# Cross-partition reductions through TensorE instead of GpSimd, weight splitting on ScalarE and VectorE, and a narrower copy of the turned probabilities

## The diff under test

The three reductions across partitions leave GpSimd: TensorE turns the column of partial results into a row, VectorE reduces the row and writes the result over a full row, and TensorE turns that back into a column. The multiplication of the weight by its scale is folded into the split: ScalarE writes the scaled high half in three parts, VectorE the low half of each part, and GpSimd's subtraction goes. `PT` and its copy hold 48 columns of each block of 64 instead of all 64. In the first iteration VectorE turns the queries and keys of row 0 later, the load of the fused weight is issued earlier, and TensorE waits for the output weight only where it uses it.

```diff
-        PT = [sb(f"PT{i}", [P, 4, P]) for i in range(2)]
+        PT = [sb(f"PT{i}", [P, 4, 2 * S]) for i in range(2)]
...
+        SUMS = {"weights": (11, 3), "mean": (0, 1), "gamma": (5, 1)}
+        ORDER = list(SUMS)
+        turned = psC[:, 0:P]
+        whole = psC[:, P:2 * P]
+
+        def pe_rows(pe, which):
+
+            at, n = SUMS[which]
+            if k := ORDER.index(which):
+                pe.wait_ge(row_all, k)
+            nc.tensor.transpose(turned[0:n, :], small[:, at:at + n], ident[:]).then_inc(row_mm, 1)
+
+        def pe_columns(pe, which):
+
+            n = SUMS[which][1]
+            pe.wait_ge(row_all, ORDER.index(which) + 1)
+            nc.tensor.transpose(whole[:, 0:n], spread[0:n, :], ident[0:n, 0:n]).then_inc(col_mm, 1)
+
+        def dve_across(dve, which, op):
+
+            n = SUMS[which][1]
+            k = ORDER.index(which)
+            dve.wait_ge(row_mm, k + 1)
+            nc.vector.tensor_reduce(small[0:n, 20:21], turned[0:n, :], AX.X, op).then_inc(row_red, 1)
+            dve.wait_ge(row_red, k + 1)
+            if k > 0:
+                dve.wait_ge(col_mm, k)
+            if op == ALU.max:
+                a = nc.vector.tensor_scalar(spread[0:n, :], turned[0:n, :], small[0:n, 20:21], None, ALU.max)
+            else:
+                a = nc.vector.tensor_scalar(spread[0:n, :], turned[0:n, :], 0.0, small[0:n, 20:21], ALU.mult, ALU.add)
+            a.then_inc(row_all, 1)
...
+                if (s, t) == (-1, 1):
+                    pe.wait_ge(wq_max, 2)
+                    pe_rows(pe, "weights")
+                    pe_columns(pe, "weights")
+                if (s, t) == (0, 4):
+                    pe.wait_ge(s_abs, 1)
+                    pe_rows(pe, "mean")
+                if (s, t) == (0, 6):
+                    pe_columns(pe, "mean")
...
-                    nc.scalar.activation(PT[un % 2][:], psP[:], ACT.Copy).then_inc(p_ev, 1)
+                    nc.scalar.activation(PT[un % 2][:].rearrange("p k (v s) -> p k v s", v=2),
+                                         psP[:].rearrange("p k (v s) -> p k v s", v=2)[:, :, :, 0:S], ACT.Copy).then_inc(p_ev, 1)
...
+                    dve_across(dve, "mean", ALU.add)
+                if (s, t) == (0, 7):
+                    dve.wait_ge(col_mm, 2)
+                    nc.vector.tensor_scalar(small[:, 2:3], whole[:, 0:1], 1.0 / (E * E), None, ALU.mult).then_inc(s_prep, 1)
...
-                if nxt and t == 4:
+                if nxt and cur and t == 4:
...
-                if emb and t == 4:
+                if emb and t == (4 if cur else 5):
...
+                    if not cur:
+                        dve_turn(dve, n, p, 0)
...
-                pool.wait_ge(wq_max, 4)
-                nc.gpsimd.partition_all_reduce(small[:, 17:20], small[:, 11:14], P,
-                                               bass.bass_isa.ReduceOp.max).then_inc(wq_all, 1)
...
-                pool.wait_ge(wq_hi, 1)
-                flat16 = wq16[:].rearrange("p w k n -> p w (k n)")
-                nc.gpsimd.tensor_tensor(flat16[:, 1, :], wq_in, flat16[:, 0, :], ALU.subtract).then_inc(wq_lo, 1)
-                iterations(pool, pool_iteration, mean)
-                pool.wait_ge(g_max, 1)
-                nc.gpsimd.partition_all_reduce(small[:, 6:7], small[:, 5:6], P, bass.bass_isa.ReduceOp.max).then_inc(g_all, 1)
-                pool.wait_ge(g_all, 1)
...
-                act.wait_ge(wq_sc, 7)
-                nc.scalar.activation(wq16[:].rearrange("p w k n -> p w (k n)")[:, 0, :], wq_in, ACT.Copy).then_inc(wq_hi, 1)
+                act.wait_ge(wq_sc, 3)
+                for g in range(3):
+                    nc.scalar.activation(wq16_parts[:, 0, :, g, :], wq_parts[:, :, g, :], ACT.Identity, bias=small[:, 9:10],
+                                         scale=wq_scale[:, g:g + 1]).then_inc(wq_hi, 1)
...
+                dve_across(dve, "weights", ALU.max)
+                dve.wait_ge(col_mm, 1)
+                nc.vector.scalar_tensor_tensor(bound, whole[:, 0:3], BOUND, small[:, 14:17], ALU.mult,
...
-                    nc.vector.tensor_scalar(wq_parts[:, :, g, :], wq_parts[:, :, g, :], scale[:, g:g + 1], None,
-                                            ALU.mult).then_inc(wq_sc, 1)
+                    dve.wait_ge(wq_hi, g + 1)
+                    nc.vector.scalar_tensor_tensor(wq16_parts[:, 1, :, g, :], wq_parts[:, :, g, :], scale[:, g:g + 1],
+                                                   wq16_parts[:, 0, :, g, :], ALU.mult, ALU.subtract).then_inc(wq_lo, 1)
...
-                dve.wait_ge(g_all, 1)
-                nc.vector.reciprocal(small[:, 7:8], small[:, 6:7]).then_inc(g_sc, 1)
-                nc.vector.tensor_scalar(small[:, 8:9], small[:, 6:7], small[:, 2:3], 1.0 / QB, ALU.mult,
+                dve_across(dve, "gamma", ALU.max)
+                dve.wait_ge(col_mm, 3)
+                nc.vector.reciprocal(small[:, 7:8], whole[:, 0:1]).then_inc(g_sc, 1)
...
-                pe.wait_ge(w_o, 16 * 2)
                 iterations(pe, pe_iteration)
+                pe.wait_ge(g_max, 1)
+                pe_rows(pe, "gamma")
+                pe_columns(pe, "gamma")
...
+                sp.dma_start(wq_in.rearrange("p (k n) -> p k n", k=KT), w_qkv.rearrange("(k p) n -> p k n", p=P)).then_inc(w_q, 16)
...
```

More of the change, by code:

```diff
@@ L80, in build @@
         pmax = sb("pmax", [P, ST])
+        spread = sb("spread", [P, P])
         small = sb("small", [P, 48])
@@ L127, in build @@
         unscale = small[:, 22:23]
+        wq_scale = small[:, 45:48]
+        wq_parts = wq_in.rearrange("p (a g d) -> p a g d", g=3, d=D)
+        wq16_parts = wq16[:].rearrange("p w k (a g d) -> p w (k a) g d", g=3, d=D)
         psS = [ctx.enter_context(nc.psum_tensor(f"psS{i}", [P, SLOTS, SP2], F32)) for i in range(2)]
@@ L136, in build @@
         w_tok, w_pos, w_q, w_o, w_ffn_in = sem("w_tok"), sem("w_pos"), sem("w_q"), sem("w_o"), sem("w_ffn_in")
-        wq_max, wq_all, wq_sc = sem("wq_max"), sem("wq_all"), sem("wq_sc")
+        wq_max, wq_sc = sem("wq_max"), sem("wq_sc")
         wq_hi, wq_lo = sem("wq_hi"), sem("wq_lo")
         s_pos, s_abs = sem("s_pos"), sem("s_abs")
-        s_zero, s_one, s_const, s_prep, s_pool0 = sem("s_zero"), sem("s_one"), sem("s_const"), sem("s_prep"), sem("s_pool0")
+        s_zero, s_one, s_const, s_prep = sem("s_zero"), sem("s_one"), sem("s_const"), sem("s_prep")
+        row_mm, row_red, row_all, col_mm = sem("row_mm"), sem("row_red"), sem("row_all"), sem("col_mm")
         ld_x = [sem(f"ld_x{i}") for i in range(2)]
@@ L157, in build @@
         t_mm, t_ev, a_max = sem("t_mm"), sem("t_ev"), sem("a_max")
-        g_max, g_all, g_sc = sem("g_max"), sem("g_all"), sem("g_sc")
+        g_max, g_sc = sem("g_max"), sem("g_sc")
         x_sc, x_cl, x_hi, x_lo = sem("x_sc"), sem("x_cl"), sem("x_hi"), sem("x_lo")
@@ L265, in pe_values @@
                                               vT[up][64 * hu:64 * hu + S, g, :],
-                                              PT[un % 2][64 * hu:64 * hu + S, kk, 64 * v:64 * v + S],
+                                              PT[un % 2][64 * hu:64 * hu + S, kk, S * v:S * v + S],
                                               start=True, stop=True)
@@ L323, in pe_project @@
                 if s == 0:
-                    pe.wait_ge(wq_lo, 1)
+                    pe.wait_ge(wq_lo, 3)
             A_free(pe, s, 3 + 2 * r + ch)
@@ L348, in pe_turn_outputs @@
                 pe.wait_ge(o_sa, after(s, 1, 1))
+                if s == 0:
+                    pe.wait_ge(s_prep, 1)
                 if not (s == 0):
@@ L361, in pe_project_out @@
                 pe.wait_ge(c_ev, after(s, 2, 2))
+                if s == 0:
+                    pe.wait_ge(w_o, 16 * 2)
             elif not last(s):
@@ L728, in _ @@
                                             pattern=[[-1, S]], channel_multiplier=1).then_inc(s_const, 1)
[L730 to L734, removed]
                 pool.wait_ge(s_one, ONES)
                 pool.wait_ge(s_const, 3)
-                pool.wait_ge(wq_max, 4)
-                nc.gpsimd.partition_all_reduce(small[:, 17:20], small[:, 11:14], P,
-                                               bass.bass_isa.ReduceOp.max).then_inc(wq_all, 1)
-                pool.wait_ge(wq_all, 1)
                 pool.wait_ge(w_o, 16 * 2)
                 power1(pool, 0)
-                pool.wait_ge(wq_hi, 1)
-                flat16 = wq16[:].rearrange("p w k n -> p w (k n)")
-                nc.gpsimd.tensor_tensor(flat16[:, 1, :], wq_in, flat16[:, 0, :], ALU.subtract).then_inc(wq_lo, 1)
-                iterations(pool, pool_iteration, mean)
-                pool.wait_ge(g_max, 1)
-                nc.gpsimd.partition_all_reduce(small[:, 6:7], small[:, 5:6], P, bass.bass_isa.ReduceOp.max).then_inc(g_all, 1)
-                pool.wait_ge(g_all, 1)
+                iterations(pool, pool_iteration)
                 def pool_low2(s, b):
@@ L810, in _ @@
                 dve.wait_ge(w_q, 16 * 2)
```

(23 more changed lines are left out.)

## The computation

```python
h = concatenate([patches @ W.T + b + pos_emb, txt], axis=1)      # (128, 48, 256)
n = layernorm(h)
q, k, v = split((n @ W_qkv + b_qkv).reshape(B, 16, 48, 48), 3, axis=-1)
attn = softmax(q @ k.T * scale + causal_mask)
h = h + (attn @ v) @ W_out + b_out
xn = layernorm(layernorm(h), eps=1e-3) * ln_gamma + ln_beta
beta = mean(abs(weight));  w_q = clip(round(weight / (beta + 1e-5)), -1, 1)
gamma = max(abs(xn))                                               # over all images
y = clip(xn * 128 / gamma, -128 + 1e-5, 128 - 1e-5) @ w_q
h = h + y * (gamma * beta / 128)
```

## Where the time went without the edit

| what | value |
|---|---|
| median of 3 runs | 709.69 us (707.75 to 712.31) |
| the profiled execution's own time, its span | 704.63 us, 702.8 us |
| busy PE, DVE, ACT, POOL | 82%, 76%, 50%, 44% of the span |
| iterations after the second: 102 to 580 us | PE busy 437.49 of 478.00 us, DVE 399.18, ACT 264.00, granted clock 0.99 |
| 17 to 26 us | PE 2.86 of 9.00 us, POOL 0.76, granted clock 0.69 |
| 50 to 62.5 us | PE 4.21 of 12.50 us, DVE 3.88, POOL 1.65, granted clock 0.76 |
| VectorE has scaled the weights, the bias and the ones | at 21.6 us |
| TensorE's whole idle time put down to the `PT` copy | 1.8 us |

### Its profile

The page is one execution under the profiler, slowest core; times in us unless marked ns, Lnnn a source line. Parts: engine busy times, 40 slices in busy tenths (PEclk is TensorE's granted clock), DMA queues, the critical chain, the costliest instruction groups (busy, mean ns, idle before and its releaser), DMA issues.

```text
span 702.8 us, 23927 instructions
## 1 busy us (share of the span) xinstructions
PE 575.6 (82%) x10400; PEld 424.6 (60%) x10400; DVE 535.9 (76%) x999; ACT 348.9 (50%) x675; POOL 307.6 (44%) x333
## 2 busy tenths in 40 slices
PE   4374989998989898989898989898999899853554
PEld 3242666676767676767676767676776667642333
DVE  4563678788888888888888888888878877534697
ACT  0131645455555555555555555556564736332562
POOL 0332535354535353636363636363636353200554
PEclk9576999999999999999999999999999896765699
DMA  7101010101010101010101010100000000000133
GB/s 231 55 29 46 2 49 3 47 2 48 3 48 2 48 3 48 2 48 2 49 3 47 3 47 3 47 2 25 3 10 2 3 3 3 2 1 0 78 126 157
DMA packets 11848, 23.29 MB, mean 33 GB/s; under 512 B 2144, under 2 KB 5856, under 8 KB 11744
## 3 DMA queue, kind: packets, MB, share of 16 engines
q1 hardware_dynamic: 11744, 21.77, 9.2%
HBM read 13.37 MB, written 6.29 MB: 28 GB/s over the span
## 4 chain that ended last, share of the span: by engine, by line
DVE 37%; PE 35%; issue 13%; POOL 8%; ACT 4%; DMA 1%; SPq 1%; POOLq 0%; DVEq 0%; ACTq 0%
PE psA L329 6%; PE psO L264 6%; PE psA L304 6%; DVE Sm L537 5%; PE psS L235 5%; DVE qT L649 4%; PE psP L248 4%; DVE z L602 4%; DVE O L560 4%; DVE qkv L639 3%; DVE kT L649 3%; POOL kp L510 3%; DVE mx L541 3%; DVE st L654 2%; PE psC L365 2%
## 5 line engine op out<-in xcount | busy, mean ns | idle before, releaser
L485 POOL TENSOR_TENSOR Pr<-Sm,mx 128x384 f32<-128x384 f32 x128 | 109.7, 858 | 256.9 <-DVE mx L541 249.1
L401 ACT ACTIVATE PT<-psP 128x512 f32<-128x512 f32 x128 | 78.0, 609 | 179.4 <-PE psP L248 179.0
L537 DVE SCALAR_TENSOR_TENSOR Sm<-psS,small,mask 128x384 f32<-128x384 f32 x128 | 76.3, 596 | 80.9 <-PE psS L235 80.9
L329 PE MATMUL psA<-wq,hT 128*128 128x384 f16 x576 | 113.6, 337 | 17.9 <-DVE qkv L639 15.6
L264 PE MATMUL psO<-PT,vT 48*17 48x48 f32 x4096 | 115.9, 209 | 1.9 <-ACT PT L401 1.8
L264 PEld LDWEIGHTS psO<-PT,vT 48*17 48x17 f32 x4096 | 96.4, 97 | 33.0 <-issue 27.1
L248 PE MATMUL psP<-ident,Pr 128*128 128x128 f32 x512 | 87.5, 296 | 8.2 <-ACT Pr L406 8.2
L235 PEld LDWEIGHTS psS<-kT,qT 32*48 32x48 f16 x4096 | 65.8, 98 | 42.0 <-issue 39.6
L235 PE MATMUL psS<-kT,qT 32*48 32x48 f16 x4096 | 82.4, 182 | 1.4 <-DVE kT L649 1.4
L329 PEld LDWEIGHTS psA<-wq,hT 128*128 128x128 f16 x576 | 50.2, 100 | 53.7 <-DVE qkv L639 17.7
L406 ACT ACTIVATE Pr<-Pr 128x384 f32<-128x384 f32 x128 | 66.8, 522 | 15.8 <-POOL Pr L485 15.8
(11 more groups left out here) (97 smaller groups left out, 803.8 us busy)
## 6 DMA issues: line engine op xcount, KB each, us to landing
xp<-x_patches SPq DMA_DIRECT2D x16, 384.0 KB, 3.5
out<-H SPq DMA_DIRECT2D x16, 384.0 KB, 2.3
H<-txt_whole SPq DMA_DIRECT2D x16, 240.0 KB
H<-emb SPq DMA_DIRECT2D x32, 40.0 KB
tw_sb<-tok_w SPq DMA_DIRECT2D x1, 768.0 KB, 5.1
O<-w_qkv SPq DMA_DIRECT2D x1, 768.0 KB, 6.2
H<-emb SPq DMA_DIRECT2D x16, 48.0 KB
bq_sb<-b_qkv SPq DMA_DIRECT2D x1, 384.0 KB, 7.2
```

Of the source, the lines that this page charges most:

```text
L329: mm = nc.tensor.matmul(A_bank(par, 3 + 2 * r + ch)[:, 0:384], hT16[:, hw, k, r * P:(r + 1) * P], wq16[:, ww, k, ch * 384:(ch + 1) * 384], ...
L401: nc.scalar.activation(PT[un % 2][:], psP[:], ACT.Copy).then_inc(p_ev, 1)
L485: nc.gpsimd.tensor_tensor(Pr[t % 2][:, :, 0:S], Sm[t % 2][:], mx[t % 2][:].unsqueeze(2).to_broadcast([P, SLOTS, S]), ALU.subtract).then_in ...
L537: nc.vector.scalar_tensor_tensor(Sm[t % 2][:], psS[t % 2][:, :, 0:S], unscale, mask[:].unsqueeze(1).to_broadcast([P, SLOTS, S]), ALU.mult, ...
```

## Timing with the edit

New time over old: 0.9626, so faster.

The changed kernel took 681.32 us in the median of four runs (680.62 to 688.74), the kernel before 709.0 us (707.75 to 712.31): a ratio of 0.9626, with a 95% interval from 0.9551 to 0.9701. Ratios and intervals, here and in the experiments, are of the fast runs alone (those within 1.5% of the fastest run of their kernel), medians and ranges of all runs. In the two profiled executions the spans are 702.8 and 678.8 us, 24.0 us apart; that is 3.7 us less than the gain by the medians, because the profiled execution of the kernel before took 704.6 us, 4.4 us less than the median of its runs.

The account below looks back on a forecast made before the run. The prediction took TensorE to bound the long middle, with the change acting mostly at three places elsewhere. Its terms, 5.0 + 8.2 + 3.5 + 0.2 + 1.0 + 0.3 = 18.2 us, led from 709.7 to 691.5 us, range 686 to 697 us.

Parts of the forecast that it names:

- The main cause: After each of the three reductions across partitions GpSimd stands still about 7 us; this stall leaves with the reduction.
- The terms of the standstills: Gains where the reductions leave GpSimd: prologue 5.0 us, before the first subtraction 8.2 us, last stage's start 3.5 us, gamma 0.2 us.
- in front of the first turn of probabilities: First iteration: the mean's reduction delays the first subtraction to 61.26 us, TensorE idles 8.21 us behind it; 8.2 us gained.
- at the start of the last stage: First high half ready at 649.9 us, GpSimd starts only at 653.46 us: 3.5 us gained; gamma's way over TensorE 0.2 us.
- the prologue's term: Prologue: VectorE sets the pace, normalisation of tile 0 takes 1.2 us and ends at 25.6 instead of 30.6 us; 5.0 us gained.
- what TensorE's idle time costs: Behind the mean's reduction TensorE stands idle for 8.21 us; nothing else is due there, so 8.2 us is taken.
- The step that failed: Last stage: a gain of 3.5 us was counted at its start; the sum has no term for the rest of it.
- The narrow copy: Probability copy falls from 609 ns by about 0.1 us, 128 times, 14 us of ScalarE; only 1 us counts.
- The later turns of row 0: First iteration, queries and keys of row 0 turned later by VectorE: moves little, 0.3 us gained.
- The way round over TensorE: Reduction for gamma: the way over TensorE costs about as much as the reduction itself did; 0.2 us gained.

## Looking back

### Why the prediction was wrong in size and right in direction

**The main cause stands as forecast: GpSimd's standstills.** The forecast took the 7 us for which GpSimd stands still behind each reduction across partitions as a part of the reduction's price. A reduction cost 0.4 us of GpSimd's time and about 7 us of standing still behind it, the mean's another 5.8 us ahead of it. In the kernel before, the instructions `MODIFY_POOL_CONFIG` show it; from the views of single lines, durations in ns, then first and last start:

```profile
L733 POOLq MODIFY_POOL_CONFIG  x2: 11/11/11, 48.1 to 48.1; - x2
...
L485 POOLq MODIFY_POOL_CONFIG  x2: 82/82/83, 54.3 to 54.3; - x2
...
L758 POOLq MODIFY_POOL_CONFIG  x2: 83/83/83, 646.6 to 646.7; - x2
```

From the one at 48.1 us to the mean's reduction at 53.92 us pass 5.8 us, from the one at 54.3 us, behind the reduction, to the next subtraction at 61.26 us 7.0 us, and after the one at 646.7 us the last stage's first subtraction comes at 653.46 us, 6.8 us later. The way back to ordinary instructions thus costs at least as much as the way to the reduction. What fills these times no run here shows. With the three reductions alone moved to TensorE, and nothing else of the change, the kernel took 686.9 us where the old one took 706.4 us in the same comparison, a gain of 19.5 of the 27.7 us. With the mean's reduction alone put back, the changed kernel took 695.6 instead of 681.3 us, and in its trace VectorE's first large turn (`O<-OT`) came 10.3 us later.

**The terms of the standstills had the right mechanism, and their sizes were near.** Forecast were 5.0 us in the prologue, 8.2 us in front of the first turn of probabilities, and 3.5 + 0.2 us at the start of the last stage; the two traces show 4.97, 7.87 and 3.48 + 0.27 us. That the prologue's term fits to 0.03 us is luck. The normalisation of tile 0 ended at 26.15 us, where 25.6 us was forecast, and 4.4 instead of 5.0 us earlier than before. TensorE's first scores came at 45.76 us in this execution, and at 46.49 to 47.88 us in four other profiled ones with the same prologue (the changed kernel with one edit further on); the old prologue took 50.73 and 51.43 us. So the gain is 2.9 to 5.7 us. TensorE's granted clock goes with it: from 31 to 36 us it was 0.93 in the earliest of the five and 0.66 in the latest. In the prologue the reductions alone brought only 1.6 us, for GpSimd's 3.09 us subtraction of the weight was still there and still held VectorE's normalisation back (3.95 us instead of 1.06 us). The rest belongs to the new split, which takes that subtraction away, and to the earlier start of TensorE's second embedding (13.70 instead of 15.82 us): behind the later one VectorE waited 1.88 us for the turned maximum. Which of the two gave how much no run separates.

**Mis-sized: what TensorE's idle time costs.** The forecast took only the idle time itself, 8.2 us. But the granted clock was down for longer than the idle time. In the kernel before, the windows of the first iteration (columns: length; busy PE, PEld, DVE, ACT, POOL; clock; DMA; GB/s):

```profile
52.70:62.70 10.00, 1.52 (x40) 1.12 (x39) 2.25 (x6) 0.59 (x2) 1.85 (x3) 0.69 0.26 79
62.70:70.80 8.10, 7.78 (x83) 4.45 (x84) 3.22 (x6) 1.70 (x4) 2.65 (x3) 0.54 0.01 2
70.80:98.72 27.92, 25.79 (x543) 19.62 (x540) 19.26 (x36) 17.27 (x35) 12.89 (x16) 0.94 0.04 9
```

After 10 us with 1.52 us of work TensorE got 0.54 of its clock for 8.1 us of nearly full work: 0.50 up to 70 us, 0.89 in the microsecond behind that, and 1.00 from 71 us. From the first turn to the first large turn the old kernel needed 36.03 us, the new one, at 1.00 throughout the first iteration, 32.75 us: 3.28 us that the sum left out. The clock has not all of it for certain: another profiled execution of the old code needed 34.85 us there. With the reductions alone moved it was 2.43 us, and the mean's reduction put back brought the low clock back (0.58 in the 10 us from 55 to 65 us) and 2.3 us in the same stretch. So 2 to 3 us is the size of the missing term.

**The step that failed: the last stage was taken as untouched.** Behind its start the forecast counted nothing, since its code does not change; it gave 8.9 us, the largest surprise. The stage can run in two rhythms. If VectorE's clip starts just behind GpSimd's subtraction, it takes 1.91 us and ends 0.42 us after that, and a tile takes 3.01 us; if it slips in just ahead, it takes 0.56 us, and a tile takes 2.17 us. The profiled execution of before was in the first, that of the changed kernel in the second. Both directions were forced: with the clip ordered ahead, the old kernel took 700.9 us, 5.4 us less by the medians, though the added wait itself made the tile 2.45 us; with the clip put late, the changed kernel took 692.4 us, 11.1 us more, with tiles of 3.0 us. So in that rhythm the changed kernel took about what was forecast, 691.5 us; that is in part luck, for the clock's share and the loss in the middle, told of here too, nearly cancel. In these traces the one that starts second is held up by the first: the same clip takes 0.56 us ahead of the subtraction and 1.91 us behind it, and so loses 1.35 us where the subtraction had 1.49 us to go. By what they hold each other up no run here shows.

In the traces the rhythm goes with a margin of a tenth of a microsecond. When GpSimd ends the subtraction of the fourth tile, either ScalarE's next high half is already there, and GpSimd goes straight on and starts ahead of the clip (which took 1.96 us in the old kernel, from 663.27 us), or it is not (the clip took 0.56 us in the changed kernel, from 648.19 us). In the old kernel it was there 0.06 us before (663.10 against 663.16 us); in the changed kernel it came 0.15 us after (648.23 against 648.08 us), with the reductions alone moved 0.08 us after, with the wide copy 0.04 us after, and all of those ran quick; with the mean's reduction put back it came 0.17 us after, and that ran quick too. Only one of these five traces is of the slow rhythm, so the margin is a reading and not a test. So the 8.9 us came with the change here, on a margin so small that they cannot be relied on. How often the timed runs are in which rhythm no trace shows, but their spans and mean granted clocks give a hint. Of the changed kernel three had 678.8 to 680.2 us at 0.925 to 0.932, and the fourth 686.9 us at 0.935; with the wide copy one had 689.4 us at 0.925, another 681.1 us at the same clock. These two of ten may have been in the slow rhythm. The old kernel's runs at 0.919 to 0.924 had 701.6 to 704.6 us, and with the clip ordered ahead 697.9 and 698.8 us at 0.919 and 0.924. The last stage of the quick rhythm is about 3 us shorter than that of the ordered clip (40.4 against 43.8 us) and would have put the old kernel below those, so it seems to have been in the slow one in all of them. TensorE's clock may have a part in the margin: in the old kernel it rose at 660.72 us, 0.06 us behind the start of that tile's first matrix products (eight in 1.06 us), in the changed kernel in their midst (at 646.09 us, where they run from 645.58 us for 1.28 us); but with the wide copy it had risen 0.5 us before them (645.38 against 645.92 us), and the rhythm was quick, so the clock alone does not settle it.

**The middle took 4.77 us back, and most likely not because of the change.** Of the iterations between VectorE's large turns, those with the full clock take 35.26 us in both kernels, others 36.8 us. Windows of two neighbouring iterations of the changed kernel:

```profile
117.86:153.13 35.27, 32.19 (x640) 23.92 (x638) 29.85 (x57) 18.97 (x41) 17.31 (x19) 1.00 0.08 24
153.13:189.86 36.73, 33.70 (x640) 25.33 (x638) 29.80 (x57) 19.09 (x41) 17.30 (x19) 0.95 0.08 25
```

The work is the same, the granted clock 0.95 instead of 1.00: in each long iteration it falls to 0.5 for 3.4 us (here 178.46 to 181.87 us), and that costs 1.5 us. In the changed kernel it falls, in the second of the two iterations above, just behind two microseconds in which TensorE had little to do (its busy time is the second number behind the window), but the iteration before has the same gap and keeps its clock:

```profile
141.00:142.00 1.00, 0.12 (x10) 0.01 (x2) 1.00 (x2) 0.91 (x3) 1.00 (x2) 1.00 0.09 16
142.00:143.00 1.00, 0.62 (x10) 0.45 (x12) 0.96 (x3) 0.03 (x1) 1.00 (x2) 1.00 0.00 0
143.00:144.00 1.00, 1.00 (x35) 0.92 (x32) 0.95 (x2) 0.99 (x3) 0.94 (x2) 1.00 0.00 0
...
176.00:177.00 1.00, 0.39 (x31) 0.28 (x23) 1.00 (x2) 0.93 (x3) 1.00 (x2) 1.00 0.00 0
177.00:178.00 1.00, 0.37 (x3) 0.31 (x3) 1.00 (x2) 0.24 (x1) 1.00 (x2) 1.00 0.06 16
178.00:179.00 1.00, 1.00 (x32) 0.90 (x32) 0.92 (x3) 0.79 (x2) 0.94 (x2) 0.73 0.00 0
179.00:180.00 1.00, 1.00 (x12) 0.86 (x8) 1.00 (x2) 0.96 (x3) 0.59 (x1) 0.50 0.00 0
```

Of the first twelve such iterations two were long in the old kernel's profile and six in the changed one's. But the old kernel with nothing but the clip reordered in the last stage had seven. That is one profiled execution each; it shows that the old kernel's code can have such iterations as often, and that profile spans can differ by several microseconds without any difference in the code. What brings the fall on in one iteration and not in the next stays open.

**The narrow copy: 1 us forecast, nothing measured.** Its instruction went from 609 to 502 ns, as forecast, and ScalarE's work by 13.6 us. With the wide copy put back the changed kernel took 681.25 us in place of 681.32 us, and an iteration at the full clock 35.25 to 35.3 us in both. What it did bring is that the two `PT` take 256 elements a partition less, where the spread row takes 128. The later turns of row 0, put down at 0.3 us, were measured by no run of their own.

**The way round over TensorE was sized right.** From the last partial maximum to the reciprocal of gamma the old kernel needed 1.97 us (644.74 to 646.71), the new one 1.64 us (633.45 to 635.09), through two matrix products and two small VectorE instructions: 0.3 us gained, where 0.2 us was forecast.

### What to carry to other kernels

An instruction with `MODIFY_POOL_CONFIG` around it is priced by GpSimd's standstill on both sides of it (here 5.8 and 6.8 to 7.0 us) and by what TensorE's clock loses behind it (2 to 3 us), not by the 0.4 us in the row; here two turns through TensorE and two short VectorE instructions replaced it for 1.6 us. The last stage here, in which VectorE and GpSimd nearly touch, had two rhythms with the same instructions (3.01 and 2.17 us a tile), so compare the durations of one and the same VectorE instruction (here 0.56 and 1.91 us) before a difference is put down to the code, and allow for the other rhythm in the range of a forecast. 13.6 us of work taken from ScalarE, which was busy for 50% of the span, were worth nothing measurable (681.25 and 681.32 us) where the chain of the page runs mostly over TensorE and VectorE (37% and 35% of the changed kernel's span).

### What the runs showed of the hardware that was not expected

- GpSimd stands still behind its `MODIFY_POOL_CONFIG` instructions in both directions: 5.7 to 5.8 us to the reduction (48.1 to 53.92 us and 640.5 to 646.30 us in the kernel before, 43.3 to 48.96 us with the mean's reduction put back) and 6.8 to 7.0 us back to a plain subtraction.
- A clip of 128 x 768 float32 elements by VectorE takes 0.56 us, and 1.85 to 1.96 us when GpSimd's subtraction of the same size began 0.1 to 0.2 us earlier. In the other order the subtraction takes 1.78 us instead of 1.64 us. Both ways the second loses what the first has still to run, less 0.14 us: the clip 1.35 of 1.49 us, the subtraction 0.14 of 0.28 us.
- In a middle in which TensorE is over nine tenths busy on average (479.43 of 527.60 us before, 483.48 of 532.37 us after), the granted clock fell to 0.5 for 3.4 us in two to eight of twelve iterations of the profiled executions, at 1.5 us each. In the old and the changed kernel it fell 25 to 27 us behind VectorE's large turn, just behind two microseconds with 0.76 us of work (0.39 and 0.37); in the iteration before, two with 0.74 us (0.12 and 0.62) did not bring it down.
